# Summing over states with accumulating transposes instead of products with the identity

**Trace summary.** The page is one execution under the profiler, slowest core; times in us unless marked ns, Lnnn a source line. Parts: engine busy times, 40 slices in busy tenths (PEclk is TensorE's granted clock), DMA queues, the critical chain, the costliest instruction groups (busy, mean ns, idle before and its releaser), DMA issues.

```text
span 1643.9 us, 13579 instructions
## 1 busy us (share of the span) xinstructions
PE 1325.1 (81%) x4334; PEld 832.5 (51%) x4334; DVE 1288.5 (78%) x1530; ACT 703.4 (43%) x1108; POOL 871.4 (53%) x464
## 2 busy tenths in 40 slices
PE   2266886789898976989898967989899878898766
PEld 2164652556565533656465534665565445564333
DVE  1489528967999787858999797968998878688985
ACT  1123635342556434433464534434564543435331
POOL 2026227554766464645665565646575655456652
PEclk8555899899999988989999988999999998999979
DMA  8986646233223272323123452333221722330101
GB/s 272 260 285 267 242 127 246 102 116 109 67 97 103 86 261 90 128 77 119 64 104 102 143 189 106 114 115 106 74 93 65 287 82 92 115 111 21 39 0 39
DMA packets 77867, 210.25 MB, mean 128 GB/s; under 512 B 23620, under 2 KB 23752, under 8 KB 77280
## 3 DMA queue, kind: packets, MB, share of 16 engines
q1 hardware_dynamic: 55552, 163.45, 29.0%
q10 hardware_dynamic: 22244, 45.93, 8.1%
HBM read 175.41 MB, written 33.95 MB: 127 GB/s over the span
## 4 chain that ended last, share of the span: by engine, by line
DVE 37%; PE 34%; issue 10%; POOL 8%; ACT 5%; DMA 3%; ACTq 2%; SPq 1%; DVEq 0%; POOLq 0%
PE ps L380 18%; DVE ps L963 16%; PE ps L444 10%; DVE work L980 10%; POOL work L787 6%; PE ps L437 3%; DVE work L1015 2%; DMA weight_units<-delta 2%; PE ps L509 2%; DVE ps L1030 2%; PE ps L497 1%; ACTq L546 1%; DVE du L944 1%; DMA bc_all<-bc_rows 1%; DVE gate L986 1%
## 5 line engine op out<-in xcount | busy, mean ns | idle before, releaser
L787 POOL TENSOR_TENSOR work<-bc_all,du 128x1024 f32<-128x1024 f32 x256 | 607.3, 2380 | 549.5 <-PE ps L444 541.7
L444 PE MATMUL ps<-work,cst 128*128 128x512 f32 x1024 | 498.5, 624 | 26.6 <-DVE work L980 26.6
L586 ACT ACTIVATE ps<-delta,A_sb 128x512 f32<-128x512 f32 x512 | 332.7, 682 | 380.3 <-DVE work L980 379.8
L963 DVE TENSOR_TENSOR_SCAN ps<-ps,carry,work 128x512 f32<-128x512 f32 x256 | 324.5, 1280 | 94.0 <-POOL work L787 47.1
L963 DVE TENSOR_TENSOR_SCAN ps<-ps,work 128x512 f32<-128x512 f32 x256 | 310.6, 1221 | 85.8 <-ACT ps L586 52.7
L444 PEld LDWEIGHTS ps<-work,cst 128*128 128x128 f32 x1024 | 204.2, 202 | 262.2 <-issue 209.0
L980 DVE TENSOR_TENSOR work<-ps,bc_all 128x1024 f32<-128x1024 f32 x256 | 310.0, 1211 | 0.0
L380 PE MATMUL ps<-xT,ring_b 128*128 128x512 f32 (+1 forms) x1056 | 277.3, 412 | 9.2 <-DVE conv L1032 6.3
L380 PEld LDWEIGHTS ps<-xT,ring_b 128*128 128x128 f32 (+1 forms) x1056 | 197.4, 188 | 77.5 <-issue 21.3
L380 PE MATMUL ps<-xT,ring_a 128*128 128x512 f32 x768 | 208.5, 426 | 27.0 <-DVE work L1015 18.3
L380 PEld LDWEIGHTS ps<-xT,ring_a 128*128 128x128 f32 x768 | 153.4, 201 | 75.6 <-DVE work L1015 20.0
(11 more groups left out here) (128 smaller groups left out, 1171.4 us busy)
## 6 DMA issues: line engine op xcount, KB each, us to landing
ring_b<-weight_units SPq DMA_DIRECT2D x120, 512.0 KB, 3.3
ring_a<-weight_units SPq DMA_DIRECT2D x96, 512.0 KB, 3.3
bc_all<-bc_rows ACTq DMA_DIRECT2D x64, 512.0 KB, 7.3
weight_units<-work SPq DMA_DIRECT2D x14, 512.0 KB, 3.2
weight_units<-delta SPq DMA_DIRECT2D x14, 512.0 KB, 3.7
weight_units<-xT SPq DMA_DIRECT2D x13, 512.0 KB, 3.4
weight_units<-ring_a SPq DMA_DIRECT2D x13, 512.0 KB, 3.0
bc_all<-L_ffn_qweight_gu SPq DMA_DIRECT2D x8, 688.0 KB, 16.8
```

The lines of the kernel that those rows point to most:

```text
L444: last = nc.tensor.matmul(Y, ident, slots[:, s % NSLOT, k, :], start=False, stop=(g == SPC - 1 and k == pairs - 1), skip_group_check=True)
L586: nc.scalar.activation(ps[:, s % 2 * PAIR + k, :], delta[:, c % 4, :], ACT.Exp, scale=A_sb[:, c, n:n + 1]).then_inc(exp_done, 1)
L787: nc.gpsimd.tensor_tensor(slots[:, s % NSLOT], B_bc[:, g * PAIR:(g + 1) * PAIR, :], du[:, c % 2, :].unsqueeze(1).broadcast_to([P, PAIR, T] ...
L963: ins = nc.vector.tensor_tensor_scan(state, state, slots[:, s % NSLOT, k, :], carry[:, n:n + 1] if carried(m) else 0.0, ALU.mult, ALU.add)
```

**Timings so far.**

| What | Before |
|---|---|
| Time, median of 3 | 1643.73 us (1641.23 to 1647.06) |
| Profiled execution, its own time | 1645.66 us |
| Its span | 1643.9 us |
| Granted clock of TensorE, mean | 0.897 of 2.4 GHz |
| ACT busy, POOL busy | 703.4 us, 871.4 us |
| 400 to 500 us: PE, DVE busy; clock | 91.79 us, 91.56 us; 0.98 |
| 600 to 700 us: PE, DVE busy; clock | 77.32 us, 81.09 us; 0.86 |
| 1400 to 1500 us: PE, DVE busy; clock | 92.87 us, 77.33 us; 0.97 |

**Reference program.**

```python
def step(state, xs):
    d_t, B_t, C_t, u_t = xs
    dA = jnp.exp(d_t[..., None] * A)
    state = dA * state + (d_t * u_t)[..., None] * B_t[:, None, :]
    y_t = jnp.einsum('bdn,bn->bd', state, C_t)
    return (state, y_t)
...
y = jnp.swapaxes(ys, 0, 1) + u * D_param
y = y * jax.nn.silu(gate)
return y @ W_out.T
```

**Change tried.** Each step's pair is now added by eight transposes of 128x128, four for each state, that accumulate in the bank, now called YT, which holds tokens in its partitions. The term u*D is added in the same way at the end of the chunk. ScalarE copies YT to SBUF, into the buffer `ud` that the term u*D had used. The next chunk may then start in YT, and a new item "back" turns the copy with four transposes into a bank of the ring, from where VectorE makes the gated product. TensorE adds a pair two steps behind the scan instead of three, and GpSimd makes its input term two steps ahead instead of one. Some of the other work moves by a step or a few. The diff also brings code for multiplying by C on GpSimd, which the empty `POOL_PAIRS` leaves unused: VectorE keeps all the products by C.

```diff
--- before.py
+++ after.py
-BEFORE, AFTER = -26, 10
+BEFORE, AFTER = -26, 12
...
-GATE_STEP = [-13, -11, -2, 6, 14, 22, 30, 38]
+GATE_STEP = [-13, -10, -2, 6, 14, 22, 30, 38]
...
-WOUT_STEP = [23, 38, 56, 70]
+WOUT_STEP = [23, 41, 56, 71]
...
+BACK_STEP = [SPC * (c + 1) + 3 for c in range(NC)]
+
+POOL_PAIRS = ()
...
+        order += [("back", m, c) for c in at(BACK_STEP, r)]
...
-        Y = ps[:, 4, :]
+        YT = ps[:, 4, :]
...
             def state_sum(s):
 
-                i, c, g = s // STEPS, s % STEPS // SPC, s % SPC
-                added = s not in NOT_PREADDED
+                c, g = s % STEPS // SPC, s % SPC
                 if g == 0:
-
-                    wait(pe, y_gated, s // SPC)
+                    wait(pe, yt_taken, s // SPC)
+                if on_pool(s):
+                    pe.wait_ge(pc_done, pool_pairs(s))
+                else:
+                    pe.wait_ge(p_done, vector_pairs(s))
+                for k in range(PAIR):
+                    for f in range(KT):
+                        last = nc.tensor.matmul(YT[:, f * P:(f + 1) * P], slots[:, s % NSLOT, k, f * P:(f + 1) * P],
+                                                ident, start=(g == 0 and k == 0 and f == 0), stop=False,
+                                                is_transpose=True, skip_group_check=True)
+                if g == SPC - 1:
                     pe.wait_ge(ud_ready, s // SPC + 1)
-                    nc.tensor.matmul(Y, ident, ud, start=True, stop=False, skip_group_check=True)
-                if added:
-                    pe.wait_ge(pair_added, len([k for k in range(s + 1) if k not in NOT_PREADDED]))
-                else:
-                    pe.wait_ge(p_done, s + 1)
-                pairs = 1 if added else PAIR
-                for k in range(pairs):
-                    last = nc.tensor.matmul(Y, ident, slots[:, s % NSLOT, k, :], start=False,
-                                            stop=(g == SPC - 1 and k == pairs - 1), skip_group_check=True)
+                    for f in range(KT):
+                        last = nc.tensor.matmul(YT[:, f * P:(f + 1) * P], ud[:, f * P:(f + 1) * P], ident,
+                                                start=False, stop=f == KT - 1, is_transpose=True,
+                                                skip_group_check=True)
                 last.then_inc(nsum_done, 1)
...
+                elif kind == "back":
+                    pe.wait_ge(yt_taken, NC * m + item[2] + 1)
+                    for f in range(KT):
+                        last = nc.tensor.transpose(bank(item)[:, f * P:(f + 1) * P], ud[:, f * P:(f + 1) * P], ident)
+                    last.then_inc(p_full, 1)
...
-                summed = s - 3
+                summed = s - 2
...
             def y_high(m, c):
                 part = 2 + c % 2
-                act.wait_ge(y_gated, NC * m + c + 1)
+                wait_read(act, ("back", m, c))
                 if c >= 2:
                     wait_result(act, ("wout", m, c // 2 - 1, KT - 1))
                 elif m > 0:
                     wait_result(act, ("wout", m - 1, len(WOUT_OF) - 1, KT - 1))
                 nc.scalar.copy(hl[:, part, 0, :], gate[:, c % NGATE, :]).then_inc(yh_ready, 1)
 
+            def take_sum(m, c):
+
+                act.wait_ge(nsum_done, SPC * (NC * m + c + 1))
+                nc.scalar.copy(ud, YT).then_inc(yt_taken, 1)
+
             def skip_term(m, c):
                 chunk = NC * m + c
                 if chunk > 0:
-                    act.wait_ge(nsum_done, SPC * (chunk - 1) + 1)
+                    wait_result(act, ("back", (chunk - 1) // NC, (chunk - 1) % NC))
                 act.wait_ge(u_ready, chunk + 1)
...
+                        if r == SPC * (c + 1) + 2:
+                            take_sum(m, c)
...
-                        if r == SPC * c - 2:
+                        if r == SPC * c + 4:
                             skip_term(m, c)
-                        if r == SPC * (c + 1) + 4:
+                        if r == SPC * (c + 1) + 5:
                             y_high(m, c)
...
-                if 0 <= s + 1 < TOTAL:
-                    input_term(s + 1)
+                if 0 <= s + 2 < TOTAL:
+                    input_term(s + 2)
...
             def gated_y(m, c):
-                dve.wait_ge(nsum_done, SPC * (NC * m + c + 1))
+                item = ("back", m, c)
+                wait_result(dve, item)
                 wait_read(dve, ("gate", m, c))
-                nc.vector.tensor_tensor(gate[:, c % NGATE, :], Y, gate[:, c % NGATE, :],
-                                        ALU.mult).then_inc(y_gated, 1)
+                nc.vector.tensor_tensor(gate[:, c % NGATE, :], bank(item), gate[:, c % NGATE, :],
+                                        ALU.mult).then_inc(bank_read(item), 1)
...
+                    elif kind == "back":
+                        gated_y(m, item[2])
```

More of the change, by code:

```diff
@@ L45 @@
 NRING = 3
-G_STEP = [-14, -12, -6, -4, 14, 16, 19, 21, 24, 26, 30]
+G_STEP = [-14, -12, -6, -4, 15, 17, 20, 22, 25, 27, 31]
 UP_STEP = [s + 1 for s in G_STEP]
-HIGH_STEP = [-11, -9, 13, 14, 18, 19, 23, 24, 28, 29, 33]
-GATE_STEP = [-13, -11, -2, 6, 14, 22, 30, 38]
-DOWN_STEP = [11, 16, 21, 26, 31, 36]
+HIGH_STEP = [-11, -9, 14, 15, 19, 20, 24, 25, 29, 30, 34]
+GATE_STEP = [-13, -10, -2, 6, 14, 22, 30, 38]
+DOWN_STEP = [12, 17, 22, 27, 32, 37]
 DOWN_OF = [(0, 1), (2, 3), (4, 5), (6, 7), (8, 9), (10,)]
-WOUT_STEP = [23, 38, 56, 70]
+WOUT_STEP = [23, 41, 56, 71]
 WOUT_OF = [(0, 1), (2, 3), (4, 5), (6, 7)]
@@ L64, with on_pool, pool_pairs, vector_pairs @@
 LN_STEP = -50
-STORE_STEP = [72, 72, 73, 73]
-RESIDUAL_STEP = [10, 10, 11, 11]
-NOT_PREADDED = set(range(TOTAL))
+STORE_STEP = [73, 73, 74, 74]
+RESIDUAL_STEP = [11, 11, 12, 12]
+BACK_STEP = [SPC * (c + 1) + 3 for c in range(NC)]
+POOL_PAIRS = ()
 def at(steps, s):
     return [n for n, x in enumerate(steps) if x == s]
+def on_pool(s):
+    return s % SPC in POOL_PAIRS
+def pool_pairs(s):
+    return sum(on_pool(k) for k in range(s + 1))
+def vector_pairs(s):
+    return s + 1 - pool_pairs(s)
 def width(j):
@@ L230, in build @@
         exp_done = sem("exp_done"); dbu_done = sem("dbu_done"); scan_done = sem("scan_done")
-        p_done = sem("p_done"); pair_added = sem("pair_added"); nsum_done = sem("nsum_done")
-        kept = sem("kept")
+        p_done = sem("p_done"); pc_done = sem("pc_done"); yt_taken = sem("yt_taken"); nsum_done = sem("nsum_done")
+        kept = sem("kept"); kept_pool = sem("kept_pool")
         bb_full = [sem(f"bb_full{g}") for g in range(SPC)]
@@ L236, in build @@
         sp_ready = sem("sp_ready"); delta_ready = sem("delta_ready"); du_ready = sem("du_ready")
-        ud_ready = sem("ud_ready"); y_gated = sem("y_gated"); yh_ready = sem("yh_ready"); yl_ready = sem("yl_ready")
+        ud_ready = sem("ud_ready"); yh_ready = sem("yh_ready"); yl_ready = sem("yl_ready")
         ge_done = sem("ge_done"); gate_e_done = sem("gate_e_done")
@@ L582, in decay @@
                     act.wait_ge(delta_ready, NC // 2 * m + c // 2 + 1)
-                wait(act, p_done, s - 1)
+                if s >= 2 and on_pool(s - 2):
+                    act.wait_ge(scan_done, s - 1)
+                elif s >= 2:
+                    act.wait_ge(p_done, vector_pairs(s - 2))
                 for k in range(PAIR):
@@ L676, in rows @@
                               bc_dram[g * PAIR:(g + 1) * PAIR, :].partition_broadcast(P)).then_inc(bb_full[g], 16)
-                wait(act, p_done, STEPS * m - SPC + g + 1)
+                if m > 0 and on_pool(g):
+                    act.wait_ge(pc_done, pool_pairs(STEPS * m - SPC + g))
+                elif m > 0:
+                    act.wait_ge(p_done, vector_pairs(STEPS * m - SPC + g))
                 act.dma_start(C_bc[:, g * PAIR:(g + 1) * PAIR, :],
@@ L705, in others @@
             def others(s):
+                for m, r in blocks_at(s):
+                    for c in range(NC):
+                        if r == SPC * (c + 1) + 2:
+                            take_sum(m, c)
                 for m, r in blocks_at(s):
@@ L789, in input_term, with pool_times_c @@
                                         ALU.mult).then_inc(dbu_done, 1)
[L791 to L794, removed]
+            def pool_times_c(s):
+                m, c, g = s // STEPS, s % STEPS // SPC, s % SPC
+                n = c * N + g * PAIR
+                if c == 0:
+                    pool.wait_ge(cb_full[g], 16 * (m + 1))
+                pool.wait_ge(scan_done, s + 1)
+                if goes_on(m):
+                    nc.gpsimd.tensor_copy(carry[:, n:n + PAIR], slots[:, s % NSLOT, :, T - 1]).then_inc(kept_pool, 1)
+                    pool.wait_ge(kept_pool, pool_pairs(s) - pool_pairs(STEPS * m - 1) + sum(
+                        pool_pairs(STEPS - 1) for k in range(m) if goes_on(k)))
+                nc.gpsimd.tensor_tensor(slots[:, s % NSLOT], slots[:, s % NSLOT], C_bc[:, g * PAIR:(g + 1) * PAIR, :],
```

(18 more changed lines are left out.)

**Outcome.** New time over old: 0.9435, so faster.

The changed kernel takes 1551.18 us (median of four runs, 1548.54 to 1554.13) against 1644.09 us of the kernel before in the same comparison: ratio 0.9435, 95% interval 0.941 to 0.946. The forecast was 1534 us with a range of 1485 to 1595.

What follows compares the result with a forecast made beforehand. TensorE and VectorE were both nearly full; with TensorE relieved, VectorE would bound the kernel. Of its waits, a ceiling of some 225 us, half was taken, 110 us: 1644 - 110 gives 1534 us, range 1485 to 1595.

Steps and rivals of the forecast that it cites:

- A step costs TensorE about 0.9 us less: Sums over states on TensorE: eight transposes take 0.87 us instead of 1.80 us a step, saving 240 us over 256 steps.
- TensorE stops being the bound, VectorE is left: From 250 us on: with shorter sums TensorE no longer bounds the kernel; VectorE's work stays unchanged at 1288.5 us busy.
- The gain is VectorE's waiting, up to some 225 us, and half of it will come back: VectorE's waits: 99.1 us for decays, 79.5 for input terms, about 45 smaller; half the ceiling taken, 110 us.
- the reason that the prediction gave for it: VectorE's 99.1 us of waits for decays: ScalarE makes them late because it stands behind results of TensorE.
- A clock that falls gives some of it back: TensorE's granted clock falls where it is less busy (0.86 at 77 of 100 us, 0.98 at 92), returning some time.
- The forecast's way to a slower kernel: Clock at 0.5 for long stretches doubles projections, ScalarE's blocking wait holds up decays: near 1690 us; slower by over 0.3%: 0.06.
- Chunk boundaries keep a chain of sum, copy, transposes back and gated product, with a shorter wait of TensorE: Chunk ends: the chain stays, with 32 more ScalarE copies; TensorE's 121.9 us wait becomes a shorter one for ScalarE's copy.

**Why the prediction was right.**

**The main cause.** The sums over states became short: eight accumulating transposes in place of two f32 products with the identity. With that alone put into the kernel before it took 1577.91 us against 1643.83, 66 of the 93 us. The other 27 us come from the order of the work, in this sequence: starting sums and input terms a step earlier brings 14 us on top of the transposes (1563.6 us), and letting ScalarE copy the bank away before the gated product brings the last 12 (1551.18 us). Without the transposes these two bring nothing (1644.38 us) and 6 us (1636.99 us against 1643.03 us) one by one, and 48 us together (1596.15 us). So the transposes are worth 45 to 66 us and the order 27 to 48 us, by which of the two is put in first. The runs with transposes in the old order leave out turning the sum back, which takes 23.1 us of TensorE's busy time in the changed kernel.

**A step costs TensorE about 0.9 us less.** Forecast: 0.87 us in place of 1.80 us. Timeline of TensorE in the changed kernel, where two steps follow each other:

```profile
1407.62 1.91 PE L458 MATMUL ps<-cst,work 128*128 128x128 f32 x16
```

The weight loads of fifteen of them (PEld), from the same view:

```profile
1407.62 1.67 PEld L458 LDWEIGHTS ps<-cst,work 128*128 128x128 f32 x15 [0.29 <-issue]
```

Sixteen transposes take 1.91 us, 0.96 us a step with the drain of the last, where two steps of products took 3.60 us. Right for a step at full clock. Over the program it came out smaller: a saving of 240 us was forecast, and the busy time of the sums fell by 179 us (498.5 to 319.5). Part of that is the clock: from 1459 to 1500 us, with a mean granted clock of 0.54, most single steps took 1.97 us, against 1.03 us at 1402.65 us. The Trainium skill ("TensorE: Matmul & The Clock Gate", Terms) calls the transpose mode four times faster for f32. Here, at full clock, the gain is a factor of two for the same data. The weight loads stand back to back in that row at 0.11 us each (1.67 us for 15), and each transpose needs one of its own, while a product with the identity needed only two for the same data, one for each of its two records.

**TensorE stops being the bound, VectorE is left.** Right for the sums, too strong for the rest. VectorE's busy time did not move (1288.5 and 1284.1 us), its share rose from 78% to 83%, and TensorE came to wait 140.2 us for products by C where it had waited 23.1 us. But 25% of the chain that ended last still runs through TensorE (34% before): the sums fell from 10% to 3% of it, the projections and output products kept 18 to 19%.

**The gain is VectorE's waiting, up to some 225 us, and half of it will come back.** The place of the gain was right: 222.6 us of waits before, 127.9 after, and their difference of 94.7 us is the gain. The share was a guess, not worked out from rows, and it is the term that made the forecast 17 us too low: 42% came back, not half. That it lay so near is in part luck, since two things that the forecast did not see offset each other. The wait for input terms went almost whole (79.5 to 1.3 us). The wait for decays hardly went (99.1 to 87.6 us), and the reason that the prediction gave for it, that ScalarE stands behind results of TensorE, holds for the smaller part of what is left. ScalarE's timeline after, where VectorE then waits 3.37 us for a decay:

```profile
275.51 1.30 ACT L615 ACTIVATE ps<-delta,A_sb 128x512 f32<-128x512 f32 x2
276.73 0.69 ACT L724 ACTIVATE delta<-ps,dtb 128x512 f32<-128x512 f32 x1
277.30 0.69 ACT L725 ACTIVATE sp_l<-ps,dtb 128x512 f32<-128x512 f32 x1
278.09 1.06 ACT L731 ACTIVATE sp_l<-sp_l 128x1024 f32<-128x1024 f32 x1
279.16 1.28 ACT L732 ACT_TABLE_LOAD   x1
280.45 1.06 ACT L732 ACTIVATE sp_l<-sp_l 128x1024 f32<-128x1024 f32 x1
281.53 1.28 ACT L615 ACT_TABLE_LOAD   x1
282.82 1.30 ACT L615 ACTIVATE ps<-delta,A_sb 128x512 f32<-128x512 f32 x2
```

And VectorE's timeline, the scan that waited (in brackets the idle time before it, and what ended it):

```profile
283.55 1.23 DVE L1014 TENSOR_TENSOR_SCAN ps<-ps,work 128x512 f32<-128x512 f32 x1 [3.37 <-ACT ps L615]
```

Between two pairs of decays ScalarE makes a softplus, with a table load to the logarithm and one back to the exponential, and waits for nobody. There are 15 such places among the scans, and the waits of VectorE that end there add up to 63.7 of the 87.6 us. Reckoned in the same way it was 65.8 of 99.1 us before, so this part stayed about as it was with TensorE's list shorter. The other thing unseen was the order of the work, which the forecast gave no term of its own and which brought 27 us of the 93 on top of the transposes. Each load takes 1.28 us here, which is the figure of the Trainium skill ("ScalarE: Activation LUTs", What ACT_TABLE_LOAD costs) for the load itself. That section adds about 1.38 us of drain to a switch, and these rows don't show it: the load at 279.16 us follows the instruction before it within 0.01 us, and so does the next one after it.

**A clock that falls gives some of it back.** The mean granted clock did fall, from 0.897 to 0.844, and to 0.69 between 1400 and 1500 us. It cost the whole kernel nothing that shows: the projections and output products, unchanged work, were 743.5 us busy before and 735.8 us after (four groups each), and VectorE was 94.4% busy in those 100 us, so that TensorE's slower steps there held up little:

```profile
1400.00:1500.00 100.00, 66.62 (x301) 53.86 (x301) 94.44 (x90) 44.68 (x67) 68.75 (x33) 0.69 0.05 16
```

The columns are the stretch, its length, the busy time of PE, PEld, DVE, ACT and POOL, the granted clock, and two of the DMA. The forecast's way to a slower kernel was long stretches at the lower level that hold up the scan. Stretches with much of the lower level came (0.67 in the mean from 1412 us to the end), but they did not hold up the scan. The Trainium skill ("TensorE: Matmul & The Clock Gate", Part 4: PE-mode transpose) says of a transpose that "it doesn't count as PE-busy the same way". By that rule a kernel with more transposes would get a lower clock at the same busy share. The traces don't settle it: one pair of stretches of 100 us is alike (0.86 at 77.3 us busy before, 0.87 at 77.1 after), another is not (0.90 at 74.9 before, 0.82 at 74.1 after). The profiled executions of the four kernels with transposes had a mean clock of 0.842 to 0.846 at 72 to 76% busy, those of the four with products 0.894 to 0.915 at 81 to 84%.

**Chunk boundaries keep a chain of sum, copy, transposes back and gated product, with a shorter wait of TensorE.** Right. Where TensorE had stood 121.9 us for the gated product, it stood 34.6 us for ScalarE's copy. It is also where the order of the work pays. With the sums and the input terms one step later again, and the copy left at its place, ScalarE stood 101.2 us before its copy, with the decays behind it, and the kernel took 1583.05 us; with them earlier it stood 7.7 us. Whether a later place for the copy would have saved some of these 32 us was not run.

**What to carry to other kernels.**

Where two engines are both nearly full and feed each other, name the wait that a change removes, and then ask what bounds the engine behind it: taking VectorE's wait for input terms away by starting earlier gained nothing in the kernel before (1644.38 us). It gained 14 us once the sums were short, and 41 us with the sums as long as before once ScalarE's copy freed the bank (1596.15 against 1636.99 us). A sum of f32 tiles by products with the identity can be made by accumulating transposes instead, at about half of TensorE's time for a step (1.91 against 3.60 us for two), if one more transpose at the end is cheap and the partial sums are not needed in between. A copy that frees a bank early needs its input early too, when the copying engine works in order; with products, early sums and early copy together brought 48 us where each alone brought 6 or less; with transposes they brought 27 us together, while the copy alone cost 5 us (1583.05 against 1577.91 us).

**What was not expected of the hardware.**

Accumulating f32 transposes in one PSUM bank, 68 to a chunk, ran at the rate of the plain ones: 0.11 us each while they follow each other. A single record of the same instruction shows 0.27 us or more (0.31 us in the mean of 2048), since the records overlap in time: sixteen of them fill 1.91 us, and all 2048 fill 319.5 us, not 635. So the length of one record is no price for the engine's list. And in the kernel before, starting sums and input terms a step earlier took away 73.8 of the 79.5 us of waits for input terms and left the time within 0.2% of what it was.
